# A two-layer graph transformer: projections of queries and keys ahead of the value projections, and the last value projections behind the first scores

**Profile.** One profiled execution on the slowest core, in us unless ns is written; L12 is line 12 of the kernel. 1 busy time (PEld: TensorE's weight loads), 2 busy tenths in 40 slices (PEclk: granted clock), 3 DMA queues, 4 the chain that ended last, 5 costly groups with the idle time before them and its releaser, 6 DMA issues.

```text
span 4991.8 us, 123168 instructions
## 1 busy us (share of the span) xinstructions
PE 4626.5 (93%) x44044; PEld 3942.3 (79%) x44044; DVE 3032.2 (61%) x5730; ACT 3029.6 (61%) x5863; POOL 1185.2 (24%) x1311
## 2 busy tenths in 40 slices
PE   2999999999899998998989989899898998989998
PEld 2788787878788787887878878788787887878877
DVE  2553865548665585645856458564684646846467
ACT  2662866539565395744957449574594735946368
POOL 0021420224102241023410334003330034301242
PEclk9999999999999999999999999999999999999999
DMA  8232231231402314024140241302413124142141
GB/s 281 63 117 56 64 89 47 113 80 47 105 23 113 91 38 103 27 108 96 39 102 23 108 96 42 100 22 108 103 35 104 41 85 103 35 108 87 40 107 56
DMA packets 127819, 400.03 MB, mean 80 GB/s; under 512 B 23296, under 2 KB 46464, under 8 KB 123648
## 3 DMA queue, kind: packets, MB, share of 16 engines
q1 hardware_dynamic: 108592, 340.27, 22.0%
q0 software_dynamic: 18640, 51.94, 4.6%
HBM read 236.01 MB, written 30.28 MB: 53 GB/s over the span
## 4 chain that ended last, share of the span: by engine, by line
PE 40%; issue 39%; DMA 7%; POOL 6%; SPq 6%; DVE 2%; ACT 1%; POOLq 0%; DVEq 0%; ACTq 0%
PE ps L1046 12%; PE ps L1034 7%; PE ps L1080 7%; SPq L356 5%; PE ps L949 4%; PE ps L951 4%; PE ps L950 4%; DMA arena<-stg 2%; DMA A<-in_adj 1%; DMA wv<-split_v 1%; POOL O L657 1%; POOL stat L431 1%; POOL O L673 1%; POOL X L669 1%; DMA arena<-O 1%
## 5 line engine op out<-in xcount | busy, mean ns | idle before, releaser
L902 DVE CUSTOM_DVE_ANT_0 T<-ps,A 128x1024 f32<-128x1024 f32 x1184 | 1446.7, 1223 | 726.7 <-PE ps L1020 534.6
L798 ACT ACTIVATE T<-T,nmax 128x1024 f32<-128x1024 f32 x1280 | 1488.1, 1163 | 94.3 <-DVE nmax L902 94.3
L1046 PE MATMUL ps<-ident,T 128*128 128x128 f32 x10240 | 1356.2, 277 | 1.9
L1046 PEld LDWEIGHTS ps<-ident,T 128*128 128x128 f32 x10240 | 1189.6, 143 | 211.3 <-issue 114.1
L786 ACT COPY PT<-ps 128x512 f32<-128x512 f32 x1280 | 749.1, 585 | 523.2 <-PE ps L1046 519.7
L1080 PE MATMUL ps<-PT,V 128*48 128x128 f32 (+1 forms) x20480 | 913.7, 275 | 10.5 <-DVE O L884 5.1
L1080 PEld LDWEIGHTS ps<-PT,V 128*48 128x48 f32 (+1 forms) x20480 | 752.2, 115 | 121.8 <-issue 79.5
L1034 PE MATMUL ps<-arena 96*128 96x512 f32 x1536 | 569.1, 454 | 76.1 <-DMA arena<-stg 55.1
L914 DVE COPY PT<-ps 128x512 f32<-128x512 f32 x768 | 527.2, 686 | 33.4 <-PE ps L1046 31.7
L1020 PE MATMUL ps<-arena 48*128 48x512 f32 x3072 | 448.7, 426 | 80.0 <-DMA arena<-stg 69.9
L499 DVE TENSOR_TENSOR hT<-V,hT 128x512 fp32r<-128x512 f32 x192 | 146.1, 764 | 490.5 <-ACT hT L829 490.5
(11 more groups left out here) (97 smaller groups left out, 6805.6 us busy)
## 6 DMA issues: line engine op xcount, KB each, us to landing
arena<-split_ff SPq DMA_DIRECT2D x96, 768.0 KB, 15.4
A<-in_adj SPq DMA_DIRECT2D x120, 512.0 KB, 3.5
arena<-stg SPq DMA_DIRECT2D x328, 128.0 KB, 5.8
wqk<-split_qk SPq DMA_DIRECT2D x100, 384.0 KB, 5.6
arena<-stg POOLq DMA_DIRECT2D x216, 128.0 KB, 5.6
arena<-stg SPq DMA_DIRECT2D x112, 192.0 KB, 6.0
wv<-split_v SPq DMA_DIRECT2D x17, 1152.0 KB, 9.0
arena<-stg POOLq DMA_DIRECT2D x80, 192.0 KB, 5.0
```

Of the source, the lines that this page charges most:

```text
L798: nc.scalar.activation(T[:, s % TS, :], T[:, s % TS, :], ACT.Exp, bias=nmax[:, t, h:h + 1], scale=-1.0, accum_out=rsum[:, t, h:h + 1]).the ...
L902: nc.vector.tensor_tensor_reduce(T[:, s % TS, :].rearrange("p (a n) -> p a n", a=2), ps[:, 2 * (s % 2):2 * (s % 2) + 2, :], adj_rows(l, t) ...
L1046: mm = pe.transpose(ps[:, t_bank(i, part), k * P:(k + 1) * P], T[:, i % TS, kk * P:(kk + 1) * P], ident[:])
```

**Starting point.**

| what | value |
|---|---|
| median of three runs | 4986.79 us |
| the profiled execution, its own time | 4993.63 us |
| its span in the profile | 4991.8 us |
| TensorE matmul busy | 4626.5 us (93%) |
| VectorE busy | 3032.2 us (61%) |
| ScalarE busy | 3029.6 us (61%) |
| GpSimd busy | 1185.2 us (24%) |
| TensorE's granted clock over the span | 0.975 of full |

**Reference program.**

```python
def layer0(x, attn_bias, ...):                      # 8 heads
    q, k, v = split_heads(x @ wq + bq), split_heads(x @ wk + bk), split_heads(x @ wv + bv)
    scores = jnp.einsum('bhqd,bhkd->bhqk', q, k) * scaling + attn_bias[:, None, :, :]
    attn = jax.nn.softmax(scores, axis=-1)
    ctx = jnp.einsum('bhij,bhjd->bhid', attn, v).transpose(0, 2, 1, 3).reshape(b, n, d)
    x = _rmsnorm(x + ctx @ wo + bo, alpha1, gamma1)
    return _rmsnorm(x + jax.nn.silu(x @ w1 + b1) @ w2 + b2, alpha2, gamma2)

def layer1(input_graph, adj, ...):                  # 12 heads
    q, k, v = ...                                   # the same with Wq, bq, Wk, bk, Wv, bv
    scores = jnp.einsum('bhqd,bhkd->bhqk', q, k) / jnp.sqrt(HD) + beta * adj[:, None, :, :]
    scores = jnp.where(adj[:, None, :, :] > 0, scores, -9e15)
    probs = jax.nn.softmax(scores, axis=-1)
    return jnp.einsum('bhqk,bhkd->bhqd', probs, v).transpose(0, 2, 1, 3).reshape(...)

x = _layernorm(x + layer0(x, adj, ...))
x = _layernorm(x + layer1(x, adj, ...))
```

**Change tried.**

- The order of the units: the x units and all qk units come first but for four value units among them, and the other four value units are the last of the layer. The last four units of the first layer and the last three of the second are projected inside the attention loop, between the first scores, and VectorE evacuates them between its first passes over scores.
- TensorE enters the loop when the units that used banks 0 to 3 are evacuated; the transposes wait for the units in their banks, and the first product with V for all.
- The copies of the first two tiles (u = 0 and 1) go by halves of 512 columns, each as soon as its half is staged, so as twice as many DMAs of half the size.
- The score rows that VectorE writes lie in other memory: in the first layer in a part of the arena that this layer leaves free (`T0`), in the second the first two in `PT` slots over `stg`, behind a wait for the copies of tile 3.
- The last tile of the second layer is staged in `O` alone, and the second block of adjacency rows of the second layer is loaded after the copies of tile 3, where it was loaded after all copies had landed.

```diff
@@ -46,10 +46,15 @@
 
 
 UNITS = ([("x", k, 0) for k in range(KT)] + [("qk", u, 0) for u in range(2)] + [("v", t, 0) for t in range(TPC - 1)]
-         + [("x", k, 1) for k in range(KT)] + [("v", TPC - 1, 0)] + [("qk", u, 1) for u in range(2)]
-         + [unit for j in range(QT - TPC) for unit in (("qk", 2 + j, 0), ("qk", 2 + j, 1), ("v", TPC + j, 1))])
+         + [("x", k, 1) for k in range(KT)] + [("qk", u, 1) for u in range(2)]
+         + [("qk", 2, 0), ("qk", 2, 1), ("v", TPC - 1, 0)] + [("qk", u, c) for u in range(3, QK) for c in range(NC)]
+         + [("v", t, 1) for t in range(TPC, QT)])
 PROJ = len(UNITS)
 SPLIT = PROJ - QT
+VLATE = PROJ - TPC
+LATE = (4, 3)
+PE_LATE = ({-3: (0, 1), -1: (2, 3)}, {-3: (1,), -2: (2, 3)})
+DVE_LATE = ({-2: (0, 1), -1: (2,), 0: (3,)}, {-3: (1,), -2: (2, 3)})
 TR = 2 * NC * KT
 HU = NC * FT
 LAST = 4
@@ -71,7 +76,14 @@
 
 def bank_of(l, n):
 
+    if n >= VLATE:
+        return ((7, 4, 5, 6) if l == 1 else (6, 4, 5, 7))[n - VLATE]
     return ((7, 4, 5, 6, 0, 1, 2, 3) if l == 1 else (2, 3, 0, 1, 4, 5, 6, 7))[n % 8]
+
+
+def last_in_bank(l, n, bank):
+
+    return max((m for m in range(n) if bank_of(l, m) == bank), default=None)
 
 
 def head_pieces(layer, m):
@@ -106,16 +118,18 @@
 
 
 HELPED = (5, 12)
+COPIES = [(u, c) for c in range(NC) for u in range(2)] + [(u, 0) for u in range(2, QK)]
 
 
 def stack_dmas(layer, m, is_k):
 
 
     out = []
-    for row, h, off, n in head_pieces(layer, m):
-        for part, blk, at in stack_copies(layer, is_k, h):
-            queue = int((len(out) + 1) * HELPED[0] // HELPED[1] > len(out) * HELPED[0] // HELPED[1])
-            out.append((row, n, part, blk, h, at + off, queue))
+    for c in range(NC if m == 0 else 1):
+        for row, h, off, n in head_pieces(layer, m):
+            for part, blk, at in stack_copies(layer, is_k, h):
+                queue = int((len(out) + 1) * HELPED[0] // HELPED[1] > len(out) * HELPED[0] // HELPED[1])
+                out.append((row, n, part, blk, h, at + off, c, queue))
     return out
@@ -167,6 +181,10 @@
         rsum = sb("rsum", [P, QT, HEADS[1]])
         OT = sb("OT", [P, 2, P])
         stat = sb("stat", [P, QT, 13])
+        first = ExitStack()
+        sb("below_T0", [P, 20 * N], at=first)
+        T0 = sb("T0", [P, TS, N], at=first)
+        first.close()
         arena = sb("arena", [P, 24 * N], F32R)
@@ -345,15 +363,17 @@
             sp.wait_ge(out_ready, b * QT + t + 1)
             sp.dma_start(out[b, t * P:(t + 1) * P, :], O[:, t, :]).then_inc(out_done[t], 16)
 
-        def copy_stacks(eng, b, l, u, mine):
+        def copy_stacks(eng, b, l, u, chunk, mine):
+
 
             m, is_k = u // 2, u % 2
-
-            wait_alone(eng, proj_done, b * 2 * PROJ + l * PROJ + done("qk", u, 1))
-            for row, n, part, blk, h, at, queue in stack_dmas(l, m, is_k):
-                if queue == mine:
-                    dst = arena[at:at + n, stack_col(l, blk, h):stack_col(l, blk, h) + N]
-                    eng.dma_start(f32(dst), f32(staging(l, u, part)[row:row + n, :])
+            cols = slice(chunk * CH, (chunk + 1) * CH) if m == 0 else slice(0, N)
+            wait_alone(eng, proj_done, b * 2 * PROJ + l * PROJ + done("qk", u, chunk if m == 0 else 1))
+            for row, n, part, blk, h, at, c, queue in stack_dmas(l, m, is_k):
+                if queue == mine and (m > 0 or c == chunk):
+                    col = stack_col(l, blk, h)
+                    dst = arena[at:at + n, col + cols.start:col + cols.stop]
+                    eng.dma_start(f32(dst), f32(staging(l, u, part)[row:row + n, cols])
                                   ).then_inc(stacked[queue][stack_sem(l, m, is_k)], 16)
 
         def wait_stacks(eng, b, l, m, is_k):
@@ -371,11 +391,17 @@
 
             if (l, u) != (1, QK - 1):
                 return stg[:, u % 2, part, :]
-            return wqk[:, 2:4, :].rearrange("p i n -> p (i n)")[:, 0:N] if part else o_space(0).bitcast(F32R)
+            return o_space(2 * part).bitcast(F32R)
 
         def adj_rows(l, t):
 
-            return o_space(1) if l == 1 and t == 0 else A[:, (t + 1) % AS, :]
+            return o_space(1) if l == 1 and t == 0 else A[:, (t + 1 - l) % AS, :]
+
+        def t_slot(l, s):
+
+            if l == 0:
+                return T0[:, s % TS, :]
+            return PT[:, 2 + s, :, :].rearrange("p k q -> p (k q)") if s < 2 else T[:, s % TS, :]
 
         def pt_slot(i):
@@ -467,6 +493,9 @@
                 dve.tensor_tensor(xT[:, 1, i, sl], src, f32(xT[:, 0, i, sl]), ALU.subtract).then_inc(proj_done, 1)
             else:
                 m, is_k = i // 2, i % 2
+                if (l, i, c) == (1, QK - 1, 0):
+
+                    dve.wait_ge(mask_ready, b * QT + 1)
                 dve.scalar_tensor_tensor(
                     out=staging(l, i, 1)[:, sl], in0=src, scalar=bqk[:, l % 2, is_k, m:m + 1],
                     in1=f32(staging(l, i, 0)[:, sl]), op0=ALU.add, op1=ALU.subtract).then_inc(proj_done, 1)
@@ -575,19 +604,16 @@
                         first_weights(sp, l)
                         sp.wait_ge(x_ready, b * QT + QT)
                         sp.dma_start(adj_rows(l, 0), adj[b, 0:P, :]).then_inc(adj_in[0], 16)
-                    for u in range(QK):
-                        copy_stacks(sp, b, l, u, 0)
-                        if u + 4 < QK:
+                    for u, c in COPIES:
+                        copy_stacks(sp, b, l, u, c, 0)
+                        if u + 4 < QK and c == 1:
 
                             sp.wait_ge(proj_ready, b * 2 * PROJ + l * PROJ + done("qk", u, 1))
                             sp.dma_start(f32(wqk[:, u, :]), d_qk[l, (u + 4) // 2, u % 2]).then_inc(wqk_in[u], 16)
-                        if u == 3 and l == 0:
-
-                            sp.dma_start(adj_rows(l, 0), adj[b, 0:P, :]).then_inc(adj_in[0], 16)
-                    if l == 1:
-
-                        wait_stacks(sp, b, l, KT - 1, 1)
-                    for t in range(1, QT):
+                        if u == 3:
+
+                            sp.dma_start(adj_rows(l, l), adj[b, l * P:(l + 1) * P, :]).then_inc(adj_in[l], 16)
+                    for t in range(1 + l, QT):
                         if t >= AS:
 
                             sp.wait_ge(sum_ready, b * NSTEP + STEP0[l] + (t - AS + 1) * HEADS[l])
...
@@ -862,7 +888,7 @@
                 for l in (0, 1):
 
 
-                    for n in range(KT, PROJ):
+                    for n in range(KT, PROJ - LATE[l]):
                         lo_unit(dve, b, l, n)
                         if l == 1 and n == PROJ - QT:
@@ -897,12 +923,17 @@
                             if s >= TS:
 
                                 dve.wait_ge(pt_ready, b * 2 * NSTEP + 2 * (STEP0[l] + s - TS) + 2)
+                            if l == 1 and s == 0:
+
+                                wait_stacks(dve, b, 1, 1, 1)
                             wait_alone(dve, scores_ready, b * NSTEP + STEP0[l] + s + 1)
 
                             nc.vector.tensor_tensor_reduce(
-                                T[:, s % TS, :].rearrange("p (a n) -> p a n", a=2), ps[:, 2 * (s % 2):2 * (s % 2) + 2, :],
+                                t_slot(l, s).rearrange("p (a n) -> p a n", a=2), ps[:, 2 * (s % 2):2 * (s % 2) + 2, :],
                                 adj_rows(l, t).rearrange("p (a n) -> p a n", a=2), -1.0, BIG, ALU.add, ALU.min,
                                 nmax[:, t, h:h + 1]).then_inc(sum_ready, 1)
+                        for v in DVE_LATE[l].get(i, ()):
+                            lo_unit(dve, b, l, VLATE + v)
                         if 0 <= i < n and not acts_b(l, i):
                             dve.wait_ge(pt_ready, b * 2 * NSTEP + 2 * (STEP0[l] + i) + 2)
                             if i >= PTS:
@@ -955,8 +986,9 @@
                 kind, i, c = UNITS[n]
                 at = bank_of(l, n)
                 bank = ps[:, at, :]
-                if n >= 8:
-                    pe.wait_ge(proj_done, b * 2 * PROJ + l * PROJ + n - 7)
+                before = last_in_bank(l, n, at)
+                if before is not None:
+                    pe.wait_ge(proj_done, b * 2 * PROJ + l * PROJ + before + 1)
                 elif l == 1:
                     if 1 <= n <= 3:
                         pe.wait_ge(h_hi, b * HU + HU - 3 + n)
@@ -997,12 +1029,12 @@
             with nc.Fori(0, B, engines=[pe.engine], hint_back_edge=True) as b:
                 for l in (0, 1):
 
-                    for n in range(KT, PROJ):
+                    for n in range(KT, PROJ - LATE[l]):
                         project(b, l, n)
 
 
                     n, G, vc = STEPS[l], GROUP[l], VCOL[l]
-                    pe.wait_ge(proj_done, b * 2 * PROJ + (l + 1) * PROJ)
+                    pe.wait_ge(proj_done, b * 2 * PROJ + l * PROJ + 1 + max(last_in_bank(l, VLATE, a) for a in range(4)))
                     for i in range(-AHEAD, n + G + 2):
                         s = i + AHEAD
                         if l == 0 and s < n and s % 2 == 0:
```

(19 more changed lines are left out.)

**Effect.** The edit saved 1.6% of the run time.

| | before | after |
|---|---|---|
| median | 4991.34 us (4 runs, 4981.08 to 4999.58) | 4910.4 us (4 runs, 4901.31 to 4920.09) |
| ratio | | 0.9839, 95% interval 0.981 to 0.9869 |
| span of the profiled execution | 4991.8 us | 4896.1 us |
| TensorE matmul busy | 4626.5 us | 4594.5 us |
| span less TensorE busy | 365.3 us | 301.6 us |

The kernel is 81 us faster. The profiled execution of after is its fastest one (4901.31 us), so the spans differ by more, 95.7 us. TensorE did the same 44044 matmuls in 32 us less busy time and was idle for 64 us less.

The account below looks back on a forecast made before the run. TensorE (93% busy) was taken to bound the kernel. Savings of 8 us in the first layer and 6 in the second, 14 an item, were taken as 12, 96 us for eight items: 4890 us, range 4850 to 4940.

Parts of the forecast that it names:

- Where the gain lies: Between the projections and a full attention loop, in every item: only TensorE's idle time there can be given back.
- The first layer, 8 us: Start of the first layer's loop: moved value units fill gaps; 5.3 us go and some 3 us more, 8 us.
- the 5.3 us wait ahead of the first scores: First layer, from the last value unit's end at 748.2 us to the first scores at 753.45: claimed to go.
- 3 us of gaps in the loop: Start of the first layer's loop: value units moved there fill some 3 us of its gaps.
- The second layer, 6 us: Second layer: scores about 7 us earlier, 3 given back by moved units, and a 2.03 us wait gone: 6 us.
- the first scores about 7 us earlier: Second layer, entry into the dense loop: first scores expected about 7 us earlier.
- Value units give back 3 us in the second layer: Second layer's loop start, which is dense: the moved value units cost 3 of the 7 us won.
- a wait of 2.03 us goes: Second layer, TensorE's wait at 1142.53 us: expected to go, as the adjacency rows come earlier.
- A unit was put at 1.6 us: Value units on TensorE: about 1.6 us each, so 6.4 us in the first layer and 4.8 in the second move.
- 12 us an item after a discount for the busy DMA: Whole item: 14 us saved, taken as 12 for the shared busy DMA and VectorE's evacuations at the loop's start.
- The way to the other side: Projections: query and key units outrun copies and weight loads, smaller copies lengthen the chain; 1.5 us a layer, about 5010; slower 0.03.

**Why the prediction was right, and where it missed.**

The prediction was 4890 us (4850 to 4940), 96 us faster than 4986.79; measured were 4910.4 us against 4991.34, 81 us faster. The main cause of the measured outcome is the early start of the first halves' copies. The staging buffers of queries and keys are held by copies into the score operands. In the second layer of the second item these filled the DMA engines (busy share 1.01 to 1.05 from 1084 to 1099 us) only after they had stood at 0.3. With the first two tiles copied by halves, each half when it is ready, and nothing else changed, the kernel took 4912.74 us; with everything else of the change and whole copies 4962.95 us; with the same halved copies issued only when the tile is whole, 5004.25 us.

- **Where the gain lies: the place right, the kind in part.** The prediction said that only TensorE's idle time between the projections and a full score loop could be given back. The first layer up to the end of its scores fell by 8.0 us an item, the second by 4.5 us, and the feed-forward between them grew by 0.6. But of the 95.7 us between the profiled executions only 64 are idle time; 32 are shorter busy time for the same matmuls (see the clock below).
- **The first layer, 8 us: right in size, in part by luck.** It was worked out as the 5.3 us wait ahead of the first scores and 3 us of gaps in the loop, all gone. TensorE's waits for copies at these scores fell from 69.9 to 29.8 us, 5.0 us an item and not 8.3, and its whole idle time there by 5.1. The other 2.8 us are busy time, for which the prediction had no term. By cause: the halved copies alone gave 6.2 us an item, the rest of the change alone 4.3, both together 8.0. They take partly the same wait, and 2.5 us an item are counted twice when the two are added. The prediction named the halves but gave them no term of their own.
- **The second layer, 6 us: too much, 4.5 measured.** The failed step is "the first scores about 7 us earlier". They came 4.6 us earlier. The chain from tile 1 to tile 4 gave 5 us, as the halved copies alone do (4.7 us earlier). The rest of the change gave nothing there: with whole copies the first scores came at 59.9 us, as before. The chain of copies sets that start, not TensorE's work. Three value units have left the stretch (TensorE busy for 45.0 us an item where it was 49.6), and it stands idle there for 10.3 us as before, where the halved copies alone leave 6.1. In the second item 2.15 us of this are a new wait for the split of x, and 2.82 us one for weights. Another reason is that the mask of the first adjacency rows, 1.96 us on VectorE, is tied to a unit's number and so landed between the halves of tile 4; made one unit sooner, the first scores came another 2.4 us earlier. That kernel took 4894.26 us, though its interval overlaps with the changed kernel's.
- **Value units give back 3 us in the second layer, a wait of 2.03 us goes: the sum was near, the reason for the wait too narrow.** That would have made the loop 1 us longer; it got 0.1 us longer. With the value units ahead of the loop it was 2.3 us shorter, so they cost about that there. A unit was put at 1.6 us beside times that span 1.75 (746.42 to 748.17 us); three of them took 4.6 us of TensorE's work out of the stretch ahead, 1.5 each, so the size holds. The wait of TensorE for masked rows (15.1 us over the eight items) is gone. The prediction put this down to the earlier load of the adjacency rows. With the rows loaded late again only 3.1 us of it came back, since the value units in the loop hide it too; without them, but with the early load, it was gone as well.
- **12 us an item after a discount for the busy DMA: a little too much.** The medians give 81 / 8 = 10.1, the two profiled executions 95.7 / 8 = 12.0.
- **The way to the other side: real, but smaller than the gain.** The prediction's rival was that query and key units without value units between them outrun the copies and weight loads, 1.5 us more a layer. They did outrun something: TensorE's waits for the split of x rose from 86.4 to 109.8 us, or from 4.7 to 31.0 us without the longest wait of each (81.7 and 78.8 us), 3.3 us an item. Its waits for weights fell from 16.4 to 8.6 us, but with whole copies they were 41.8 us. Smaller, more numerous copies did lengthen the time by 14 us when nothing started earlier; the early start outweighed it.
- **Missing: the clock.** In a window, the last three figures are TensorE's granted clock (1.00 is 2.4 GHz, 0.50 is 1.2 GHz), the busy share of the DMA engines and GB/s. TensorE's busy time fell by 32 us for the same matmuls, and the prediction had no term for it. Before, 5 us windows at the start of the first layer's loop had a granted clock of 0.50, and twelve score matmuls took 2.93 us after a wait of 5.28; after the change they took 1.64 after a wait of 1.91. The windows of before (us, TensorE busy and its matmuls, then those figures):

```profile
753.00:758.00 5.00, 2.93 (x12) 0.50 1.02 256
758.00:763.00 5.00, 3.65 (x16) 0.50 0.50 137
```

And those of after, from the same place in the loop:

```profile
725.00:730.00 5.00, 4.44 (x28) 1.00 1.03 225
730.00:735.00 5.00, 2.59 (x16) 0.91 1.05 209
```

The Trainium skill says in "TensorE: Matmul & The Clock Gate", Part 1, that the throttled clock is the default and activity lifts it, and its table has two levels. The trace agrees: the levels here are 0.50 and 1.00, and at the starts of the loops above the low one follows the wait of 5.28 us and not that of 1.91. How much of the gain the clock bought is open: with the halved copies alone TensorE was busy for 4621.2 us and idle for 290.8, in the changed kernel busy for 4594.5 and idle for 301.6, and the medians are within 3 us. So the shorter busy time was largely met by more waiting. That most of the matmuls at the low clock stood where the loop waited anyway is argued, not shown.

**What to carry to other kernels.**

Where a buffer is held by outgoing copies and the DMA engines stand idle ahead of a stretch in which they are full, send what is ready at once, in halves if need be: here 77 us came from that alone, and splitting without the earlier issue cost 14 us. Work taken out of a stretch whose end is set by such a chain turns into waiting there: ahead of the second layer's first scores an item had 49.0 us of work and 6.1 idle with the halves alone, and 45.0 and 10.3 in the changed kernel. Two remedies for the same wait don't add: try each alone, and look at the stage in both layers, since one of them may pay in one stage only (the value units behind the first scores: worth 8.6 us an item in the first layer, 2.2 us lost in the second). When the order of units changes, look for side work that is tied to a unit's number.

**What the runs showed of the hardware that was not expected.**

- An order of units changed what the clock cost. With all value units ahead of the loop, those held up for 4.01 us in the first layer ran their first matmuls at the granted clock of 0.50 (0.52 us for 384 columns, 0.33 us at 1.00). That placement was expected to lose 2 us an item in the first layer and lost 8.6, of which 3.6 are longer busy time and 4.9 idle time.
- Splitting copies of 128 and 192 KB into halves, with the same bytes and the same moment of release, cost 0.36% of the whole kernel (ratio to before 1.0036, 1.0025 to 1.0046). Where in the DMA path this goes was not isolated.
